# Second rotation weights and chunks of keys queued behind the first row of maxima, without the filling matmuls

## What was changed

`own_weights(1)` leaves front step 6 of SyncE's order, and chunk 0 of the keys leaves step 4. Chunk 0 is issued at step 11, after the maxima's row (step 9) and the key rows of quad 1 (step 10); `own_weights(1)` follows at tick 0 of the first quad, chunks 1 and 2, which stood at step 11, at its ticks 4 and 5. The row of the second pair of heads is issued at tick 4. TensorE's four filling matmuls, at the steps 4, 5, 9 and 10, are left out.

```diff
-FILL = (4, 5, 9, 10)
@@ SyncE @@
             for m in front_steps:
                 moves(m - LEAD)
-                if m == 6:
-                    own_weights(1)
                 if m == 10:
                     quad_rows(1)
-                if m == 4:
+                if m == 11:
                     chunk(0)
-                if m == 11:
-                    for c in range(1, STAGE):
-                        chunk(c)
             for q in range(NQ):
                 for n in range(TICKS):
                     moves(TICKS * q + n)
+                    if q == 0 and n == 0:
+                        own_weights(1)
+                    if q == 0 and n in (4, 5):
+                        chunk(n - 3)
@@ TensorE @@
             for n in front_steps:
                 ready(n - LEAD)
                 maxima_row(n - LEAD)
-                if n in FILL:
-                    wait("turn_q_done", 3)
-                    mm(ps_score[:, 1, :], k_a[:, 0, 0:P], k_a[:, 0, :], start=True, stop=True)
                 beside(n)
```

## The program it belongs to

```python
x  = _layernorm(src, ln1_g, ln1_b)
q, k, v = x @ wq, x @ wk, x @ wv            # 16 heads of width 8
p  = pe @ wp                                # relative positions
ac = jnp.einsum('bihd,bjhd->bhij', q, k)
bd = ...                                    # q . p at the distance i - j
att = jax.nn.softmax((ac + bd) * scale, axis=-1)
src = src + jnp.einsum('bhij,bjhd->bihd', att, v).reshape(Bs, Ss, Ds) @ wo
h  = jax.nn.relu(jnp.einsum('bsd,edh->bseh', x2, keys))
out = src + jnp.einsum('bseh,ehd,bse->bsd', h, values, gate)
# whole: x + main_attention(xn) * silu(out)
```

## Baseline

| | before |
|---|---|
| three runs, us | 169.1, 165.99, 166.49 (median 166.49) |
| time of the profiled execution, us | 167.47 |
| its span on the slowest core (core 2), us | 165.7 |
| spans of the 8 cores, us | 163.5, 163.6, 165.7, 162.7, 163.8, 164.2, 164.0, 163.6 |
| TensorE busy | 156.4 us (94%) |
| VectorE busy | 119.2 us (72%) |
| ScalarE busy | 102.9 us (62%) |
| GpSimd busy | 101.1 us (61%) |
| mean granted TensorE clock, die 0 and die 1 | 0.998, 0.991 |

### Profiler output for the unedited kernel

How to read it: one execution, slowest core, us unless ns; L and a number is a source line. 1 busy time by engine, 2 the same in 40 slices (tenths; PEclk the granted TensorE clock), 3 DMA queues, 4 the chain that set the end, 5 groups by cost and what they waited for, 6 DMA issues and landing times.

```text
span 165.7 us, 2465 instructions; the slowest of 8 cores (162.7 to 165.7 us)
## 1 busy us (share of the span) xinstructions
PE 156.4 (94%) x783; PEld 108.1 (65%) x783; DVE 119.2 (72%) x238; ACT 102.9 (62%) x196; POOL 101.1 (61%) x90
## 2 busy tenths in 40 slices
PE   6999998699999999999999999999998999999980
PEld 2447774576474756468465637888876888888970
DVE  4539999699596987979682872567467875699153
ACT  3086989598477895778585963536955391486021
POOL 5694767389878775699930330250059999997021
PEclk9999999999999999999999999999999999999999
DMA  5993451623230300313120244000048969000001
GB/s 115 261 277 126 126 163 47 105 75 91 64 103 17 115 0 6 112 25 95 64 91 1 74 122 129 0 0 4 18 96 333 358 246 319 40 4 0 0 0 65
DMA packets 7765, 16.10 MB, mean 97 GB/s; under 512 B 1156, under 2 KB 2632, under 8 KB 7752
## 3 DMA queue, kind: packets, MB, share of 16 engines
q1 hardware_dynamic: 7176, 14.76, 29.6%
q10 hardware_dynamic: 576, 1.18, 2.3%
HBM read 13.58 MB, written 0.85 MB: 87 GB/s over the span
## 4 chain that ended last, share of the span: by engine, by line
PE 85%; DMA 8%; DVE 2%; ACT 2%; issue 1%; POOL 1%; DVEq 0%
PE ps_acc L762 9%; PE ps_score L748 9%; PE ps_score L749 8%; PE ps_guard L704 5%; DMA k_b<-spill_gate 4%; PE ps_turn L704 4%; PE ps_acc L660 3%; PE ps_acc L968 3%; PE ps_acc L965 3%; PE ps_acc L966 3%; DMA u_b<-rowmaxT 2%; PE ps_turn L689 2%; PE ps_guard L886 2%; PE ps_turn L942 2%; PE ps_score L942 2%; PE ps_score L948 2%
## 5 line engine op out<-in xcount | busy, mean ns | idle before, releaser
L1088 DVE TENSOR_REDUCE rowmax<-ps_guard 128x1 f32<-128x512 f32 x34 | 22.8, 683 | 8.5 <-PE ps_guard L704 8.4
L1519 POOL TENSOR_TENSOR u_b<-rot_a,u_a 78x512 fp32r<-78x512 f32 x16 | 20.9, 1304 | 12.4 <-ACT u_a L1333 12.2
L748 PE MATMUL ps_score<-u_a,k_a 128*128 128x512 f32 x56 | 23.0, 411 | 2.0 <-DMA u_b<-rowmaxT 2.0
L1507 POOL TENSOR_TENSOR rot_a<-rot_a,rot_b 128x512 f32<-128x512 f32 x16 | 20.5, 1281 | 5.0 <-DVE rot_b L1084 4.8
L1572 POOL TENSOR_TENSOR u_b<-prob,u_a 128x512 fp32r<-128x512 f32 x12 | 15.2, 1295 | 12.1 <-ACT u_a L1458 12.1
L749 PE MATMUL ps_score<-u_b,k_b 107*128 107x512 f32 x56 | 22.1, 395 | 0.0
L1088 DVE TENSOR_REDUCE rowmax<-ps_turn 128x1 f32<-128x512 f32 x30 | 19.9, 683 | 1.2 <-PE ps_turn L704 1.1
L1404 ACT ACTIVATE prob<-ps_score 128x512 f32<-128x512 f32 x28 | 16.5, 597 | 6.3 <-PE ps_score L749 5.8
L1404 ACT ACTIVATE over_vals<-ps_score 128x512 f32<-128x512 f32 x24 | 14.0, 594 | 7.2 <-PE ps_score L749 7.2
L762 PE MATMUL ps_acc<-prob,vhead 128*32 128x512 f32 x64 | 16.5, 604 | 0.0
L748 PEld LDWEIGHTS ps_score<-u_a,k_a 128*128 128x128 f32 x56 | 10.5, 188 | 8.6 <-issue 4.5
(11 more groups left out here) (268 smaller groups left out, 404.6 us busy)
## 6 DMA issues: line engine op xcount, KB each, us to landing
k_b<-spill_gate SPq DMA_DIRECT2D x6, 512.0 KB, 6.6
k_a<-spill_gate SPq DMA_DIRECT2D x5, 512.0 KB, 9.2
stage<-in_keys SPq DMA_DIRECT2D x8, 256.0 KB, 3.1
stage<-in_values SPq DMA_DIRECT2D x8, 256.0 KB, 2.9
u_b<-u_a SPq DMA_DIRECT2D x8, 112.0 KB
prob<-in_main SPq DMA_DIRECT2D x1, 643.0 KB, 10.2
tables_pack<-in_tables ACTq DMA_DIRECT2D x1, 512.0 KB, 10.3
spill_k<-u_b SPq DMA_DIRECT2D x2, 256.0 KB, 2.2
```

The costliest lines, as they stand in the source:

```text
L748: mm(o, k_a[:, slot(h), keys_at], u_a[:, slot(h), :], start=True, stop=False)
L1088: eng.tensor_reduce(rowmax[:, n // TICKS, n % TICKS:n % TICKS + 1], work["guard", n][0], X, ALU.max)\
L1507: eng.tensor_tensor(rot_a[:, h % 2, :], rot_a[:, h % 2, :], rot_b[:, h % 2, :], ALU.add)\
L1519: eng.tensor_tensor(u_b[0:D, slot(h), :], rot_a[0:D, h % 2, :], u_a[0:D, slot(h), :].bitcast(F32), ALU.subtract).then_inc(s["u_lo_done"], 1)
```

## Timing with the edit

Change in run time: +0.81%.

| | before | after |
|---|---|---|
| median of 7 runs, us | 166.49 | 167.41 |
| lowest run, us | 165.99 | 167.02 |
| ratio to the kernel before, 95% interval | | 1.0081 [1.005, 1.0113] |
| profiled execution, us | 167.47 | 167.35 |
| its span on the slowest core, us | 165.7 (core 2) | 165.5 (core 6) |

The change makes the kernel slower by 0.8%, or about 1.3 us, clear of noise. The ratio is taken over the fast executions alone: the seven times of before hold two slow ones (169.1 and 184.8 us), and its other five lie between 165.99 and 166.54 us. The slowest cores of the two profiles are no fair pair: core 2 of before has its own accident, the late row, while its other seven cores end at 162.7 to 164.2 us. The same core against itself, and one stretch of it, says more.

The account below looks back on a forecast made before the run. VectorE was taken to bound the front's end. Fills 0 to -0.3 us, late row and chunk +0.3 to +0.8 and fewer late first rows gave about +0.2 us: 166.7 us, 80% between 165.2 and 168.3.

Parts of the forecast that it names:

- The sum: Whole kernel: fills 0 to -0.3 us, late row and chunk +0.3 to +0.8, fewer late first rows: about +0.2 us.
- its largest term: Second row 0.6 us late and chunk 0 just fitting, with the weights' 256 KB beside them: +0.3 to +0.8 us.
- the stated range: Time of the whole kernel after the change: 165.2 to 168.3 us, held at 80%, around 166.7 us.

Follow-up runs that it names:

- the two repaired kernels: The kernel after with chunk 0 back at front step 4, ratio 1.0021; the kernel after with own_weights(1) at tick 6 instead of tick 0, ratio 1.0022.

## Afterwards

### Why the prediction was right in its direction and small in its size

- **VectorE bounds the end of the front, so the four filling matmuls give nothing when they go: right.** VectorE is busy 5.00 of 5.00 us with and without them. Left out alone they changed the time by a ratio of 1.0005 [0.9983, 1.0027], and the first score began at the same moment within 0.1 us. The clock did not fall either: the granted clock is 1.00 in both windows of the front's end (20 to 25 and 25 to 30 us) after as before.
- **The long landing of the first row on core 2 (3.99 us) is an accident of one core, and moving other DMAs from in front of it gains nothing on most cores: right as far as shown.** Its score started 2.2 us earlier after the change, but the wait of 2.0 us that it caused was also absent from all 8 cores of the kernel with only the fills left out, whose weights and chunk 0 still stood in front of the row. What made it late was not found.
- **The weights delay the second row by 0.6 us, the row and chunk 0 both just fit, and together they cost +0.3 to +0.8 us: the place was right, and the size was right for the mean core only.** Over the stretch from the first row's transpose to the first summing matmul the cores lost 0.65 us in the mean (15.26 us against 14.61), and their whole spans 0.6 us (164.2 against 163.6).
- **About +0.2 us for the kernel: too small.** Measured was 167.41 us and a ratio of 1.0081 [1.005, 1.0113], about +1.3 us. The sum took the low end of its largest term, set up to 0.3 us of gain from the fills against it where leaving them out changed nothing that could be measured, and priced one typical core. That 167.41 us lies within the stated range is owed in part to the range's width of 3 us. Four things were missed:
  - Chunk 1 was not looked at. It is issued behind the second row, 26.1 to 27.6 us after ScalarE's first copy, and ScalarE then waits for it 0.26 to 0.52 us on five of eight cores.
  - SyncE's issue was taken as fixed. The DMA of key rows right ahead of chunk 0 takes 0.42 to 1.45 us to issue, from core to core, in the kernel after. Before the change this spread met only chunks 1 and 2, which landed 3 us or more before ScalarE took them. After it, it lies in front of chunk 0, which has only 0.1 to 0.5 us to spare (measured with the chunks moved alone), and ScalarE waited for chunk 0 on five cores, for 0.18 to 1.24 us.
  - The second row was later than forecast, for the same reason. Measured against the first row it came 0.75 to 2.36 us later than before, not 0.6. A row about 1 us late costs next to nothing: with the weights alone moved (1.0 to 1.3 us late) the ratio was 1.0008 [0.9993, 1.0022]. One that is 1.5 us late held the first score that needs it back by 0.4 to 0.5 us on a core without a wait for chunk 0.
  - A typical core was priced where the slowest of eight counts. The cores each lose a different 0.1 to 1.5 us, on top of ends that differ anyway, and the slowest core's span rose by 1.1 us in the median (165.6 against 164.5) where the mean core's rose by 0.6.
- **The main cause of the loss, as measured:** chunk 0 of the keys, moved to a place from which it lands only as ScalarE needs it, with 2.6 us of issue and 256 KB of weights right behind it and in front of the second row and chunk 1. Neither half does it alone: with only the chunks moved the ratio was 1.0006 [0.9992, 1.002], with only the weights moved 1.0008. With everything moved except chunk 0, which kept its early place, it was 1.0021 [1.0001, 1.0041]. With chunk 0 late and chunk 1 put ahead of the weights it was 1.0051 [1.0034, 1.0069]; this interval overlaps the one with chunk 0 early a little, and the one of the whole change as well. With the weights issued behind chunks 1 and 2 it was 1.0022 [0.9997, 1.0048], and the stretch was back at 14.62 to 14.67 us.
- **Left open.** How the loss divides between chunk 0, the second row and chunk 1: on core 1, the worst one, the row landed only 0.15 us before the bank that chunk 0 held up came free. How the loss at chunk 0 divides between the issue ahead of it and the weights beside it: it landed in 3.33 us in the mean with the weights close behind and in 3.02 to 3.08 without, but the eight values overlap (2.7 to 4.0 against 2.8 to 3.3). The issue of the key rows' DMA was short in the traces with only the chunks moved (0.42 to 0.73 us), with only the weights moved (0.29 to 0.56), with the weights last (0.34 to 0.48) and with chunk 0 early (0.39 to 0.50), so none of them shows what a long issue would do there. And the two repaired kernels sit 0.2% above the kernel before in time, at the edge of their intervals, with nothing left in the stretch that was looked at; executions with a long issue would be one reason, which no trace shows. The two moves with the fills kept were not run.
- Two rules of the Trainium skill bear on this. DMA: Bandwidth & Descriptors, section "Issuing engines are not separate DMA queues", says that DMAs issued by several engines share the same 16 DMA engines, and that spreading them saves only the time of initiating them, usually small beside the DMA. Here that time is not small: on the path, the four weights' DMAs of 64 KB took 2.6 us of SyncE, mostly 0.6 to 0.7 us each, where one landed 2.0 to 3.2 us after its issue. Their issue from another engine was not tried. The same page, section "Anatomy of one DMA — SWDGE (gpsimd) path", puts, for that path, most of a fixed cost of about 2 us down to the receipt of the write. The first row, 4 KB, is issued by SyncE and so on another path; in the kernel before, its reader started 2.09 us after its issue on core 0, which is about the same size. Which part of that is the receipt no run here shows.

### What to carry to other kernels

When DMAs are reordered on one issuing engine, list for each one behind the moved place the time of issue, the landing and the reader's start, and do it for the ones behind a wait too: here the row was looked at, and the chunk behind it was not. A slack of 0.1 to 0.5 us is none where an issue in front varies by 1 us and the slowest of eight cores is the time. Put small, late-needed copies (here the weights, first read at tick 14 of the first quad) behind the early-needed ones, and test a change of two moves part by part and whole, as two parts that are free alone can cost 0.8% together.

### What the runs showed of the hardware

- One and the same DMA of key rows (64 KB, `k_b<-spill_k`) is not issued in one time: it took from 0.29 to 1.63 us of SyncE, on different cores and runs of these kernels (0.42 to 1.63 on the 8 cores with only the fills left out, where it cost nothing).
- The landing of one and the same 256 KB chunk (chunk 0 in the kernel after) varied from 2.7 to 4.0 us between cores of one execution.
- TensorE with up to 0.23 us idle in 5 us of the front, in place of the fills, and with a wait of 0.92 us afterwards on core 1, was granted its full clock: 1.00 in each window of 5 us from 20 to 30 us on core 2 and from 25 to 45 us on core 1.
